# The first chunk's feed-forward products read their weights from the buffers in which these are prepared

## The diff under test

The ring buffers and the two unit buffers become one region, `wreg`: six unit buffers of seven slots during the first chunk, and afterwards a gate/up ring of eight and the down ring of two in the same place. The first chunk's matmuls read the unit buffers directly. It runs gate/up in 12 blocks of 14 steps, each with half the output columns (8 matmuls a step in place of 16, elementwise tiles 256 wide), and each down pass in three rounds of 14 steps with two of the six contraction tiles (4 matmuls a step in place of 12), so that the 128x512 additions into `xt` are made three times. Each block or round uses one pair of units; the pair three later is loaded into its buffers once it is done. The units are still written to HBM, seven slots of each in place of eight, for the later chunks. In the first chunk all seven remainders of a block are computed on GpSimd; before, three of them were and VectorE did four.

In the setup all eight `xs` loads go to buffers of their own and start at once, the query/key bias is added when the result is copied out and not by matmuls, only two units are combined ahead of the residual additions, projection and row transposes use different banks so that they alternate by sub-tile, statistics are finished per sub-tile, and three of seven row remainders move to VectorE. The first gate/up steps wait for their own row combination and not for all. In later chunks the row transposes of the next chunk stand after steps 0, 1, 2 and 3 of the second down pass (before: 0, 2, 4 and 6), and the work behind them is spread over its steps.

```diff
...
 NJ = 6
-RING = 4
-UNITS = ([("gu", J, kd, u) for J in range(3) for kd in range(2) for u in range(2)]
-         + [("dn", 0, k) for k in range(6)]
-         + [("gu", J, kd, u) for J in range(3, 6) for kd in range(2) for u in range(2)]
-         + [("dn", 1, k) for k in range(6)])
-UNITS_FIRST = 6
-LAST_OF_J = {J: max(i for i, un in enumerate(UNITS) if un[0] == "gu" and un[1] == J) for J in range(NJ)}
-LAST_OF_P = {p: max(i for i, un in enumerate(UNITS) if un[0] == "dn" and un[1] == p) for p in range(2)}
-
-UNIT_AT = {}
-for _q, _us in ((0, range(6, 10)), (1, range(10, 14)), (2, range(14, 18)),
-                (3, range(24, 28)), (4, range(28, 32)), (5, range(32, 36))):
-    for _j, _u in enumerate(_us):
-        UNIT_AT[("G", _q * 14 + 2 + 3 * _j)] = _u
-for _j, _u in enumerate(range(18, 24)):
-    UNIT_AT[("D", 1 + 2 * _j)] = _u
+NUB = 6
+RING = 8
+UNITS = []
+for _ph in range(2):
+    UNITS += [("gu", 3 * _ph + _j // 2, kd, _j % 2) for _j in range(6) for kd in range(2)]
+    UNITS += [("dn", _ph, k) for k in range(6)]
+NPAIR = len(UNITS) // 2
+U_GU = lambda ph, j, kd: ph * 18 + 2 * j + kd
+U_DN = lambda ph, k: ph * 18 + 12 + k
+
+
+NB0, ND0 = 12, 6 * 14
...
-        wring = sb("wring", [128, RING * 2048], F16)
-        dring = sb("dring", [128, 2 * 3072], F16)
-        big = sb("big", [128, 2 * 4096], F16)
+        wreg = sb("wreg", [128, RING * 2048 + 2 * 3072], F16)
...
+        def blocks(c, ph):
+
+            if c == 0:
+                return [(ph * 6 + j, 3 * ph + j // 2, j % 2, j) for j in range(6)]
+            return [(NB0 + (c - 1) * 6 + ph * 3 + j, 3 * ph + j, None, j) for j in range(3)]
+
+        def rounds(c, ph):
+
+            if c == 0:
+                return [((ph * 3 + j) * 14, (2 * j, 2 * j + 1), j) for j in range(3)]
+            return [(ND0 + ((c - 1) * 2 + ph) * 14, tuple(range(6)), 0)]
...
+        def g_slots(c, j, k):
+
+            if c > 0:
+                return j * 14 + k, j * 14 + k
+            i = j * 14 + k
+            return (i // 2 if i % 2 == 0 else None), (i // 2 if i % 2 == 1 else None)
+
+        def d_slot(c, j, i):
+
+            if c > 0:
+                return i
+            return (j * 14 + i) // 3 if (j * 14 + i) % 3 == 2 else None
...
+            def gu_step(c, ph, b, J, u, j, k):
+                m, kd = k // 2, k % 2
                 p = PROD[m]
-                r = q * 7 + m
-                f0 = (c * 2 + qc // 3 - 1) * 14
-                if kd == 0:
-                    e.wait_ge(d_wr[r % RING], 16 * (r // RING + 1))
-                if k == 0:
-                    if qc == 0:
-
-                        e.wait_ge(a_xc, (c + 1) * 14)
-                        e.wait_ge(g_xc, (c + 1) * 14)
-                if m in (0, 1, 3):
-
-                    if qc % 3 == 0:
+                wide = width(u)
+                if c == 0:
+                    U = U_GU(ph, j, kd)
+                    if m == 0:
+                        e.wait_ge(d_u[U % NUB], 16 * (U // NUB + 1))
+                    if m == 2:
+                        e.wait_ge(v_un, U + 1)
+                    wb = [UB(U) + SLOT_A[p] * 512]
+                else:
+                    r = (b - NB0) * 7 + m
+                    if kd == 0:
+                        e.wait_ge(d_wr[r % RING], 16 * (r // RING + 1))
+                    wb = [(r % RING) * 2048 + kd * 1024 + uu * 512 for uu in range(2)]
+                if ph == 0 and j == 0 and kd == 0:
+
+                    e.wait_ge(a_xc, c * 14 + 7 + xidx[p])
+                    xlo_done(e, c, 1, p)
...
+            def dn_step(c, ph, base, kts, j, i):
+                m, s = i // 2, i % 2
                 p = PROD[m]
-                q = c * NJ + ph * 3 + 2
-                w = f * 7 + m
+                b = blocks(c, ph)[-1][0]
                 if s == 0:
-                    e.wait_ge(d_wd[w % 2], 16 * (w // 2 + 1))
-                    e.wait_ge(a_hi, q * 7 + hidx[p])
-                    lo_done(e, q, p)
-                if m == 0:
-                    e.wait_ge(v_c, q * 6 + 2)
-                elif m == 1:
-                    e.wait_ge(a_sg, q * 4 + 3)
-                    e.wait_ge(v_h, q * 4 + 3)
-                elif m == 3:
-                    e.wait_ge(v_c, q * 6 + 6)
+                    if c == 0:
+                        for kt in kts:
+                            U = U_DN(ph, kt)
+                            if m == 0:
+                                e.wait_ge(d_u[U % NUB], 16 * (U // NUB + 1))
+                        if m == 2:
+                            e.wait_ge(v_un, U_DN(ph, kts[-1]) + 1)
+                    else:
+                        w = ((c - 1) * 2 + ph) * 7 + m
+                        e.wait_ge(d_wd[w % 2], 16 * (w // 2 + 1))
+                    if j == 0:
+                        e.wait_ge(a_hi, b * 7 + hidx[p])
+                        lo_done(e, b, p)
+
+                if j == 0 and m == 0:
+                    e.wait_ge(v_c, b * 6 + 2)
+                elif j == 0 and m == 1:
+                    e.wait_ge(a_sg, b * 4 + 3)
+                    e.wait_ge(v_h, b * 4 + 3)
+                elif j == 0 and m == 3:
+                    e.wait_ge(v_c, b * 6 + 6)
+                elif OPENS[m]:
+                    e.wait_ge(v_dn, base - 14 + {0: 10, 1: 2, 3: 12}[m] + s + 1)
                 else:
-
-                    e.wait_ge(v_dn, f * 14 + {2: 0, 4: 4, 5: 8, 6: 6}[m] + s + 1)
+                    e.wait_ge(v_dn, base + {2: 0, 4: 4, 5: 8, 6: 6}[m] + s + 1)
                 bank = PB[DBANK[BANK[m]][s]]
-                for kt in range(6):
+                for kt in kts:
+                    if c == 0:
+                        wo = UB(U_DN(ph, kt)) + SLOT_B[p] * 512
+                    else:
+                        wo = RING * 2048 + ((((c - 1) * 2 + ph) * 7 + m) % 2) * 3072 + kt * 512
                     for xi, hsrc in ((0, hH), (1, hL)):
                         off = ((p - 1) * 6 + kt) * 256 + s * 128
-                        ins = e.matmul(bank[:, :], hsrc[:, off:off + 128],
-                                       dring[:, (w % 2) * 3072 + kt * 512:(w % 2) * 3072 + (kt + 1) * 512],
-                                       start=(OPENS[m] and kt == 0 and xi == 0), stop=(kt == 5 and xi == 1),
-                                       skip_group_check=not OPENS[m])
+                        ins = e.matmul(bank[:, :], hsrc[:, off:off + 128], wreg[:, wo:wo + 512],
+                                       start=(OPENS[m] and kt == kts[0] and xi == 0),
+                                       stop=(kt == kts[-1] and xi == 1), skip_group_check=not OPENS[m])
                 ins.then_inc(p_dn, 1)
...
+            e.wait_ge(a_w, 1)
+            e.wait_ge(v_wl, 1)
+            e.wait_ge(d_b, 16)
+            e.wait_ge(d_mask, 16)
+            e.matmul(PB[1][:, 0:128], mask[0:1, 0:128], brow[:, 0:128], start=True, stop=True).then_inc(p_set, 1)
+            for kt in range(ND):
+                qkv(0, kt)
             e.wait_ge(v_set, 1)
             e.transpose(PB[0][:, 0:64], xrow(1, 3)[0:64, 512:640], idn[0:64, 0:64]).then_inc(p_set, 1)
             e.wait_ge(v_set, 2)
             e.transpose(PB[0][0:1, 64:128], xrow(1, 3)[0:64, 128:129], idn[0:64, 0:64]).then_inc(p_set, 1)
+            trq(0)
             e.wait_ge(v_set, 3)
-            e.wait_ge(d_mask, 16)
             e.matmul(PB[0][0:64, 128:192], mask[0:1, 0:64], dsm[0:1, 128:192],
                      start=True, stop=True).then_inc(p_set, 1)
-
-            e.wait_ge(a_w, 1)
-            e.wait_ge(v_wl, 1)
-            e.wait_ge(d_b, 16)
-            for kt in range(ND):
-                qkv(0, kt)
-            trq(0)
             scores(0)
             scan_a(0)
             scan_b(0)
             e.wait_ge(a_w, 2)
             e.wait_ge(v_wl, 2)
-            for s in range(NSUB):
-                proj(0, s)
+            e.wait_ge(v_set, 4)
             for i in range(NSUB):
-                x1t(0, i)
-            e.wait_ge(v_set, 4)
+                proj(0, i)
+                if i > 0:
+                    x1t(0, i - 1, 4)
+            x1t(0, NSUB - 1, 4)
...
+                    for base, kts, j in rounds(c, ph):
+                        for i in range(14):
+                            dn_step(c, ph, base, kts, j, i)
+                            ds = d_slot(c, j, i)
+                            if n < NCH and ds is not None:
+                                if ph == 0 and ds == 2:
+                                    scan_a(n)
+                                if ph == 0 and ds == 5:
+                                    scan_b(n)
+                                if ph == 1 and ds < 4:
+                                    x1t(n, ds)
...
+            def x1_lo(hf):
+
+                for p, y in ((6, 5), (7, 1), (4, 2)):
+                    e.wait_ge(a_xc, hf * 7 + xidx[p])
+                    e.wait_ge(v_y, hf * 4 + xidx[p] - 3)
+                    e.tensor_tensor(XC(x1L, p, hf), Y(y, hf), XC(x1H, p, hf), ALU.subtract).then_inc(v_xc, 1)
+
             def unit(U):
```

(190 more changed lines are left out.)

645 lines of the change are left out of this document (294 added, 351 removed).

## The program it belongs to

```python
# x: (8, 4096, 1024) float32; Wq, Wk, Wv: (64, 1024); Wo: (1024, 64)
# w_gate, w_up: (3072, 1024) int32; w_down: (1024, 3072) int32, values -127..127
def _L0_attn_ref(x, ...):
    q, k, v = x @ Wq.T + bq, x @ Wk.T + bk, x @ Wv.T + bv
    d = sigmoid(decay)
    def step(S, qkv_t):
        S = d[None, :, None] * S + v_t[:, :, None] * k_t[:, None, :]
        return S, einsum('bij,bj->bi', S, q_t)
    scan_out = scan(step, S0, (q, k, v))          # over the 4096 rows
    return x + scan_out @ Wo.T + bo
def _L0_ffn_ref(x, w_gate, w_up, w_down):
    gate, up = x @ (w_gate / 127).T, x @ (w_up / 127).T
    return (silu(gate) * up) @ (w_down / 127).T
x = layernorm(x + _L0_attn_ref(x, ...))
x = layernorm(x + _L0_ffn_ref(x, ...))
```

## Where the time went without the edit

| | before |
|---|---|
| time of 3 runs | 2241.86 us median, 2235.19 to 2267.58 |
| profiled execution: time | 2240.44 us |
| profiled execution: span of the slowest core | 2238.9 us |
| spans of the 8 cores | 2210.3 to 2238.9 us |
| TensorE busy | 2013.5 us, 90% |
| VectorE busy | 1095.6 us, 49% |
| ScalarE busy | 617.5 us, 28% |
| GpSimd busy | 464.2 us, 21% |
| HBM read, written | 336.73 MB, 54.53 MB |

### One profiled run, no edit

How to read it: one execution, slowest core, us unless ns; L and a number is a source line. 1 busy time by engine, 2 the same in 40 slices (tenths; PEclk the granted TensorE clock), 3 DMA queues, 4 the chain that set the end, 5 groups by cost and what they waited for, 6 DMA issues and landing times.

```text
span 2238.9 us, 41394 instructions; the slowest of 8 cores (2210.3 to 2238.9 us)
## 1 busy us (share of the span) xinstructions
PE 2013.5 (90%) x15045; PEld 1494.0 (67%) x15045; DVE 1095.6 (49%) x1843; ACT 617.5 (28%) x1077; POOL 464.2 (21%) x473
## 2 busy tenths in 40 slices
PE   3478577589999999999999999999999999999995
PEld 2257235449677786858686876858586877768682
DVE  3535435535455553655455554645464554545353
ACT  1222101223224331333134331333133322323130
POOL 2332001123112320133112320133013310131011
PEclk7579788889999999999999999999999999999998
DMA  8589798936435473437443463537343563536342
GB/s 194 137 217 271 181 231 237 251 107 222 165 111 173 134 237 115 171 114 234 143 149 126 160 219 121 162 117 249 114 169 121 174 203 117 166 105 206 127 142 108
DMA packets 126057, 375.08 MB, mean 168 GB/s; under 512 B 10432, under 2 KB 47297, under 8 KB 125858
## 3 DMA queue, kind: packets, MB, share of 16 engines
q1 hardware_dynamic: 111394, 319.86, 44.4%
q0 software_dynamic: 14464, 52.57, 9.8%
HBM read 336.73 MB, written 54.53 MB: 175 GB/s over the span
## 4 chain that ended last, share of the span: by engine, by line
PE 79%; DMA 14%; DVE 3%; issue 2%; ACT 1%; POOL 1%; DVEq 0%; SPq 0%; POOLq 0%; ACTq 0%
PE pb L293 45%; PE pb L324 26%; DMA wgu_s<-big 3%; DMA wring<-wgu_s 3%; DMA dring<-wdn_s 2%; DMA big<-wdnT 2%; DMA wdn_s<-big 2%; PE pb L256 2%; DMA big<-wguT 1%; PE pb L193 1%; PE pb L195 1%; PE pb L194 1%; PE pb L245 1%; PE pb L247 1%; PE pb L246 1%
## 5 line engine op out<-in xcount | busy, mean ns | idle before, releaser
L293 PE MATMUL pb<-x1H,wring 128*128 128x256 f16 x5376 | 1196.9, 275 | 60.2 <-DVE ws L654 40.5
L293 PE MATMUL pb<-x1L,wring 128*128 128x256 bf16 x5376 | 1196.2, 275 | 0.0
L293 PEld LDWEIGHTS pb<-x1H,wring 128*128 128x128 f16 x5376 | 530.3, 99 | 134.6 <-issue 65.4
L293 PEld LDWEIGHTS pb<-x1L,wring 128*128 128x128 f16 x5376 | 530.2, 99 | 69.0
L324 PE MATMUL pb<-dring,hH 128*128 128x512 f16 x1344 | 525.2, 391 | 45.9 <-DMA dring<-wdn_s 44.5
L324 PE MATMUL pb<-dring,hL 128*128 128x512 f16 x1344 | 523.7, 390 | 0.0
L708 DVE SCALAR_TENSOR_TENSOR xt<-pb,xt 128x512 f32<-128x512 f32 x224 | 153.9, 691 | 391.4 <-PE pb L324 390.9
L875 POOL TENSOR_TENSOR hL<-ws,hH 128x512 bf16<-128x512 f32 x144 | 166.5, 1159 | 788.4 <-ACT hH L446 788.1
L324 PEld LDWEIGHTS pb<-dring,hH 128*128 128x128 f16 x1344 | 134.8, 100 | 215.4 <-issue 72.0
L446 ACT CAST hH<-ws 128x512 f16<-128x512 f32 x336 | 204.8, 620 | 226.1 <-DVE ws L681 134.0
L324 PEld LDWEIGHTS pb<-dring,hL 128*128 128x128 bf16 x1344 | 134.6, 100 | 159.6 <-issue 15.7
(11 more groups left out here) (114 smaller groups left out, 1440.5 us busy)
## 6 DMA issues: line engine op xcount, KB each, us to landing
wring<-wgu_s SPq DMA_DIRECT2D x336, 512.0 KB, 4.1
dring<-wdn_s SPq DMA_DIRECT2D x112, 768.0 KB, 4.5
wgu_s<-big SPq DMA_DIRECT2D x24, 1024.0 KB, 9.0
xs<-xT SPq DMA_DIRECT2D x64, 256.0 KB, 4.7
xt<-x POOLq DMA_DIRECT2D x32, 512.0 KB, 6.2
out<-xt POOLq DMA_DIRECT2D x32, 512.0 KB, 7.1
big<-wguT POOLq DMA_DIRECT2D x24, 512.0 KB, 9.1
wdn_s<-big SPq DMA_DIRECT2D x12, 1024.0 KB, 6.2
```

The costliest lines, as they stand in the source:

```text
L293: ins = e.matmul(bank[:, u * 256:(u + 1) * 256], wring[:, wb + u * 512 + ku * 128:wb + u * 512 + ku * 128 + 128], xsrc[:, off:off + 256], ...
```

## On the chip

The edit saved 6.5% of the run time.

The time against the kernel before is 0.9353, with a 95% interval of 0.9312 to 0.9394, and the profiled execution took 2094.95 us against 2240.44. Two of the four timed runs were slowed by a lower clock on the cores of one die and are left out of the ratio; with them the plain median is 2193.23 us. By the ratio the forecast quantity is 2242.9 x 0.9353 = 2098 us, beside 2118 us forecast.

What follows compares the result with a forecast made beforehand. The prediction took DMA waits to bound the setup and first chunk, with a later chunk's 245 us as the new floor. Sum: 2242 - 109 (first chunk) - 20 (setup) = 2113, plus 5 for lost clock: 2118 us, range 2080 to 2165.

Steps and rivals of the forecast that it cites:

- the first chunk: First chunk: reads and an eighth of the writes removed, 384 us become 275, a gain of 109 us.
- the setup: Ahead of the first gate/up product: alternating sub-tiles, earlier row loads and fewer units ahead give 20 us.
- the later chunks: Seven chunks after the first: the longer ring and the earlier transposes give 0 to 5 us.
- lost clock: Whole kernel: 5 us added to the sum for clock lost in new gaps.
- The price of DMA: First chunk: 38 MB removed at 3.1 us per MB, 118 of 319 us busy queues; 200 to 215 us remain.
- the serial chain: First chunk: no product waits any longer for a write and its read in series; no separate size given.
- the 245 us of a later chunk: First chunk: a later chunk's length, about 245 us, taken as the floor for the first.
- what stands on top of the 245 us: First chunk: 30 us for VectorE stalling TensorE in down rounds and DMA nearly filling gate/up blocks, making 275 us.
- the forecast's 200 us: VectorE in the first chunk: its 173 us become about 200 with added additions and narrower tiles, less remainders.
- its three reasons: Setup: alternating sub-tiles, earlier row loads and fewer units ahead, together 20 us.
- the 4 us of idle time in a later chunk: Later chunks: 4 us idle in 240, from which 0 to 5 us were forecast as gain.
- The other side: First chunk: units and VectorE's queue chain blocks, 26 us each, 384 us; kernel 2235, not faster (same 0.03, slower 0.02).

## Looking back

### Why the prediction was right, and where it missed

The forecast was 2118 us in a range of 2080 to 2165; measured is 0.9353 of the kernel before, about 2098 us. The direction and the range held. The terms did less well: the first chunk was to give 109 us and gave 100, the setup 20 and gave 29, the later chunks 0 to 5 and gave 16, and 5 us were set aside for lost clock. That the errors of the first chunk and the setup cancel is luck.

**The main cause: the first chunk, 384.6 to 284.2 us, 100 of 145.5 us.** It has two parts of like size, the DMA time of reading the prepared weights back and the order of work, which four kernels separate:

| first chunk, us | old order | new order |
|---|---|---|
| with the reads' queue time | 384.6 | 331.5 |
| without it | 337.7 | 284.2 |

With 16.3 MB of copies put into the changed kernel, which brought the DMA engines to 325 us of work in the first chunk (before: 319), that chunk took 331.5 us and the kernel 2145.77. With seven eighths of the bytes of most reads taken out of the kernel before, the chunk took 337.7 us and the kernel 2195.25, though its DMA engines were busy only 0.70 of the time. So about 47 us came from not reading the prepared weights back, and about 53 us from the order of work: six unit buffers in place of two, and products that wait for the load and VectorE's combination of their own pair and no longer for the last write of a whole block and for a read. With the copies in, the new order kept the DMA engines 0.98 busy; the old order reached 0.83, and VectorE stood idle for 91 us of its first chunk waiting for loads into the two buffers:

```profile
L625 DVE TENSOR_TENSOR big<-big 128x512 f16<-128x512 f16 x18 | 7.5, 418 | 34.6 <-DMA big<-wguT 34.6
...
L632 DVE TENSOR_TENSOR big<-big 128x512 f16<-128x512 f16 x12 | 5.1, 424 | 56.5 <-DMA big<-wdnT 56.5
```

In the changed kernel it waits for no such load. What within the order of work gave the 53 us is not separated: the six buffers, the waits on single pairs, the smaller blocks, the remainders moved to GpSimd and the eighth of the unit writes that fell away came together.

**The price of DMA was about right.** The forecast said that the first chunk would keep 200 to 215 us of transfers, from 3.1 us per MB of the hardware queue; 0.76 x 284 = 216 us were measured, and in three kernels that move nearly the same bytes there 213 to 239 us. It said that the old first chunk waits for DMA. That is half the story: with that much DMA time the new order took 331.5 us, and 53 more were the serial chain, which the forecast named in half a sentence and gave no price. Its term for the first chunk held because it was built up from the new limit, the 245 us of a later chunk, and not down from the bytes removed.

**The step that failed: what stands on top of the 245 us.** It put 30 us there for VectorE in the down rounds and for DMA in the gate/up blocks. The measured excess is 39 us: 28 more idle TensorE than in a later chunk (30 us against 2.4) and 11 more busy time at a lower clock (253.7 us against 242.4). VectorE gave 10.2 us of waits in the down rounds; cutting most of the columns from 56 additions shortened the two passes by 3.7 and 3.6 us. It was also busier than the forecast's 200 us, 221 in the first chunk: combining the units took 70.7 us in place of 52.2, for four more units and at 516 ns an operation in the gate/up units in place of 420. No wait was put down to DMA in the gate/up blocks. The largest piece was one that the forecast did not have: with the next chunk's first two row loads put ahead of four unit writes in SyncE's program, the kernel took 2078.58 us by median and the first chunk 267 us, 17 less: 12 us of idle TensorE and 5 of busy time at a lower clock. In the changed kernel these loads stand behind writes that wait for VectorE's units, which now come at the end of the setup (one such wait of SyncE is 48.0 us long); ScalarE waits for the rows ahead of the copies that free TensorE's banks, and TensorE stands 13.7 us. The diff shows it: the writes and the loads are adjacent in one in-order program.

**Setup: 20 us forecast, 29 measured.** The residual additions start at 46.31 us in place of 70.93, so 25 us came from what lies ahead of them. Before, VectorE stood 11.97 us at 24.5 us for the third unit's load while the attention work of the first chunk queued behind it; that is 12 of the 25 us, and the rest is not traced. From there on, where the alternation by sub-tile acts, which the forecast named first of its three reasons, came 4 us: from the residual additions to the first product 45.7 us became 41.5. No run isolates any of these; they are read from the traces.

**Later chunks: 0 to 5 us forecast, 16 measured.** With the transposes put back to their old steps the later chunks took 1726.4 us against 1721.4, so 5 us are their place. Two more pieces are read from the traces and have no run of their own: 4.2 us are the waits on the gate/up ring, which are zero with a ring of eight, and 2.8 us are the bias matmuls of 64 columns in place of 192 (9.4 to 6.6 us busy in six chunks). About 4 us stay without a cause. The forecast took the 4 us of idle time in a later chunk as what could be won; over the seven chunks busy time fell as well, from 1689.4 to 1681.2 us.

**The other side** of the forecast was that units and VectorE's queue would chain the blocks to the old 384 us. That did not happen. Only with 33 MB of copies added did the new order get so long, 448 us with 439 us of transfers, and then it was the DMA engines that were full.

### What to carry to other kernels

A stage with its DMA engines 0.83 busy may have two limits in series: price the bytes and the turn-taking separately, since removing one leaves the other (47 and 53 us here). A saving is forecast best from the new limit upward, and then each in-order program is read for loads that stand behind something which now comes later: two loads behind four waiting writes cost 16 us (2093.4 to 2077.8 us of span). Look also at what the new order shortens ahead of a stage: here 25 of the 29 us of the setup came from ahead of the residual additions, and 4 from the part behind them that was rearranged.

### What the runs showed of the hardware

With 33 MB of copies from HBM to HBM added to the first chunk, which kept the DMA engines 0.98 busy, the kernel took 2259.16 us, and the copies added 6.1 us of queue time per MB on the 16 engines (5.6 to 6.9, depending on which of four kernels without copies is subtracted); with half of them it was 5.1 us per MB. The hardware queue's transfers in the kernel before took 3.1 on average. The loads of the units go through another queue, issued by GpSimd, and still landed later when only SyncE's copies were added: the median of the gate/up units' loads in the first chunk went from 8.7 us to 15.4. The changed kernel's line and then that of the kernel with 33 MB of copies:

```profile
wreg<-wguT POOLq DMA_DIRECT2D x18, 512.0 KB, 8.7
```

```profile
wreg<-wguT POOLq DMA_DIRECT2D x18, 512.0 KB, 15.4
```

The Trainium skill, "DMA: Bandwidth & Descriptors", section "Issuing engines are not separate DMA queues", says that transfers issued by different engines end up on the same 16 DMA engines; these two lines agree.

VectorE's 16-bit operations on SBUF, 419 ns by the median, lasted up to 2626 ns in the first chunk of the changed kernel, and 1.2 to 1.4 us at 347 us, where GpSimd computed seven row remainders in 9.01 us without a pause; in the kernel before, the longest lasted 1375 ns. The Trainium skill, "SBUF — State Buffer", section "SBUF: two separate sides", describes an exclusive lock of a port pair between these two engines, held for a whole instruction; the stretched operations at 347 us agree with it.

After the pause of 40.76 us in the kernel with 33 MB of copies the products came 0.21 us apart, and 0.11 us apart from 538.99 us on, that is at half and at full clock, so the pause cost more than its length:

```profile
536.43 0.42 PE L350 MATMUL pb<-x1H,wreg 128*128 128x256 f16 x1
536.65 0.42 PE L350 MATMUL pb<-x1L,wreg 128*128 128x256 bf16 x1
...
538.99 0.27 PE L350 MATMUL pb<-x1H,wreg 128*128 128x256 f16 x1
539.10 0.27 PE L350 MATMUL pb<-x1L,wreg 128*128 128x256 bf16 x1
```

A lower clock also followed a short pause: around the 2.4 us wait of the changed kernel's first transpose in a later chunk TensorE was busy 1.77 of 4 us, and the granted clock of the next 5 us was 0.66.

```profile
825.00:829.00 4.00, 1.77 (x9) 0.59 (x6) 3.98 (x7) 1.98 (x4) 0.00 (x0) 1.00 0.28 68
829.00:834.00 5.00, 4.86 (x19) 2.75 (x20) 0.00 (x0) 1.07 (x2) 0.00 (x0) 0.66 0.26 103
```
